# Two rotary attention layers: the output product in plain fp32 in place of three split products

### What is the reference?

```python
# stage 3, x is (16, 128, 256)
q, k = _rope(q, k)
scores = jnp.where(causal, jnp.einsum('bqhd,bkhd->bhqk', q, k) / sqrt(64), -1e30)
attn = jax.nn.softmax(scores, -1)
o = jnp.einsum('bhqk,bkhd->bqhd', attn, v).reshape(B, S, 32 * 64)
x = x + o @ wo                       # wo is (2048, 256)
...
# stage 4
diff = jax.nn.relu(a1 - lam * a2)    # two softmaxes a head
diff = diff / (jnp.sum(diff, axis=-1, keepdims=True) + 1e-06)
out = jnp.einsum('bhqk,bkhd->bhqd', diff, v)
out = out.transpose(0, 2, 1, 3).reshape(B, S, 16 * 128)
return out @ Wo                      # Wo is (2048, 256)
```

### Which lines change?

The output product of both stages becomes four plain fp32 matmuls a step. ScalarE writes the whole attended value to SBUF as fp32 in one copy; VectorE's subtraction is gone, and so are the splits of the output weights. The order of the work on TensorE stays. The other two attention stages (`l0x`, `l1x`) keep the three products.

```diff
-            "wo": Weights(heads(a[:, 8192:12288]), heads(ra(4096, 8192)), heads(ra(8192, 12288))),
+            "wo": Weights(heads(a[:, 8192:12288])),
...
-    n_splits = 0 if L.name == "l1x" else N if L.ctx else N + 1
+    n_splits = 0 if L.name == "l1x" else N
+    whole_out = L.rope
...
-                        if isinstance(i, int) and i == 1 and g == 1 and n_splits > N:
-                            pe.wait_ge(*w_split(n_splits))
...
+                        if whole_out:
+                            for b in range(4):
+                                mm = nc.tensor.matmul(PY[:, 0:D], B.oT32[:, h % 2, b * P:(b + 1) * P], W["wo"].raw[:, h * 4 + b, :],
+                                                      start=(h == 0 and b == 0), stop=(h == N - 1 and b == 3),
+                                                      skip_group_check=True)
...
-                    nc.scalar.activation(B.oT[0][:, g % 2, :], PO[:, :], ACT.Copy).then_inc(oT_high.sem, 1)
+                    if whole_out:
+                        nc.scalar.activation(B.oT32[:, g % 2, :], PO[:, :], ACT.Copy).then_inc(oT_ready.sem, 1)
...
-                if on(4) and not diff:
+                if on(4) and not whole_out:
                     dve.wait_ge(*oT_high(s - 3))
...
-                if on(4) and diff:
-                    dve.wait_ge(*oT_high(s - 3))
-                    nc.vector.tensor_tensor(B.oT[1][:, g % 2, :], PO[:, :], B.oT[0][:, g % 2, :].bitcast(F32),
-                                            ALU.subtract).then_inc(oT_ready.sem, 1)
```

More of the change, by code:

```diff
@@ L117, in weight_plan @@
             "wkv": Weights(grouped(b[:, 6144:8192]), grouped(ra(4096, 6144)), grouped(rb(6144, 8192))),
-            "wo": Weights(heads(b[:, 8192:12288]), heads(ra(6144, 10240)), heads(rb(8192, 12288))),
+            "wo": Weights(heads(b[:, 8192:12288])),
         }
@@ L409, in output @@
                             pe.wait_ge(*oT_ready(s - 4))
-                        if isinstance(i, int) and i == 1 and g == 1 and n_splits > N:
-                            pe.wait_ge(*w_split(n_splits))
                         if h == 0:
                             pe.wait_ge(*y_read(i))
-                        mm = product(nc, PY[:, 0:D], [(parts(lambda t: t[:, h % 2, b * P:(b + 1) * P], B.oT),
-                                                       both(lambda t: t[:, h * 4 + b, :], W["wo"])) for b in range(4)],
-                                     first=(h == 0), last=(h == N - 1), skip_group_check=True)
+                        if whole_out:
[3 more added lines that the diff above has]
+                                                      skip_group_check=True)
+                        else:
+                            mm = product(nc, PY[:, 0:D], [(parts(lambda t: t[:, h % 2, b * P:(b + 1) * P], B.oT),
+                                                           both(lambda t: t[:, h * 4 + b, :], W["wo"])) for b in range(4)],
+                                         first=(h == 0), last=(h == N - 1), skip_group_check=True)
                         if h == N - 1:
@@ L554, in step @@
                     act.wait_ge(*attended(s - 3))
-                    nc.scalar.activation(B.oT[0][:, g % 2, :], PO[:, :], ACT.Copy).then_inc(oT_high.sem, 1)
+                    if whole_out:
+                        nc.scalar.activation(B.oT32[:, g % 2, :], PO[:, :], ACT.Copy).then_inc(oT_ready.sem, 1)
+                    else:
+                        nc.scalar.activation(B.oT[0][:, g % 2, :], PO[:, :], ACT.Copy).then_inc(oT_high.sem, 1)
                 if on(3) and not diff:
@@ L994, in attention @@
         made.update({xT_high: T + 1})
-    made.update({oT_high: G})
+    if not whole_out:
+        made.update({oT_high: G})
     if splits:
@@ L2457, in program @@
         B.qT2 = tuple(chip.over("qko", k * 2 * GW, 2 * GW).rearrange("p (b n) -> p b n", b=2) for k in range(2))
+        B.oT32 = B.qko[:, 4 * GW:6 * GW].rearrange("p (b n) -> p b n", b=2)
         B.pT2 = tuple(chip.over("pT", k * GW, GW) for k in range(2))
```

### Where does the old version spend its time?

One profiled execution on the slowest core, in us unless ns is written; L12 is line 12 of the kernel. 1 busy time (PEld: TensorE's weight loads), 2 busy tenths in 40 slices (PEclk: granted clock), 3 DMA queues, 4 the chain that ended last, 5 costly groups with the idle time before them and its releaser, 6 DMA issues. The chain is left out here.

```text
span 2914.7 us, 55727 instructions
## 1 busy us (share of the span) xinstructions
PE 2321.4 (80%) x17758; PEld 2026.2 (70%) x17882; DVE 1959.1 (67%) x5284; ACT 1656.5 (57%) x5876; POOL 934.1 (32%) x1072
## 2 busy tenths in 40 slices
PE   1221699999969998998479983888888879999966
PEld 1010599999957777777359983777777769999844
DVE  3876466666667777777677773887887846555544
ACT  3221477777656555565237763777777745555521
POOL 0524233333323333333245534444444300010010
PEclk9555799999989999999679996999999989999988
DMA  5002200000000000000347762111111010000000
GB/s 220 23 26 66 88 6 4 5 4 5 2 1 1 0 0 0 0 0 0 138 135 249 250 189 76 16 14 16 14 15 16 4 35 6 5 5 5 4 1 29
DMA packets 64763, 122.05 MB, mean 42 GB/s; under 512 B 11085, under 2 KB 51312, under 8 KB 62520
## 3 DMA queue, kind: packets, MB, share of 16 engines
q0 software_dynamic: 23568, 63.85, 8.1%
q1 hardware_dynamic: 41128, 57.40, 5.6%
HBM read 99.65 MB, written 24.18 MB: 42 GB/s over the span
## 5 line engine op out<-in xcount | busy, mean ns | idle before, releaser
L571 ACT ACTIVATE p<-bank,nm 128x128 f32<-128x128 f32 x1280 | 451.4, 384 | 41.7 <-DVE nm L748 41.1
L944 POOL TENSOR_TENSOR work<-work 128x512 f32<-128x512 f32 x128 | 163.5, 1277 | 626.2 <-DVE work L677 626.2
L146 PE MATMUL bank<-weights_b_r,qko_r 128*128 128x256 f32 x1792 | 290.6, 290 | 0.0
L571 ACT ACTIVATION_READ_ACCUMULATOR p<-bank,nm 128x1 f32 x1280 | 286.7, 224 | 0.0
L386 PE MATMUL bank<-ident,p 128*128 128x128 f32 x1280 | 205.1, 284 | 80.9 <-DVE p L763 36.7
L738 DVE TENSOR_REDUCE nmr<-bank 128x4 f32<-128x512 f32 x384 | 250.5, 679 | 10.1 <-PE bank L369 9.3
L471 PE MATMUL bank<-work,weights_a 128*128 128x128 f32 x2048 | 253.4, 277 | 1.2 <-ACT qko L602 0.7
L471 PEld LDWEIGHTS bank<-work,weights_a 128*128 128x128 f32 x2048 | 248.2, 194 | 7.6 <-ACT qko L602 0.9
L146 PEld LDWEIGHTS bank<-weights_b_r,qko_r 128*128 128x128 f32 x1792 | 244.5, 193 | 0.6 <-DVE qko_r L732 0.4
L386 PEld LDWEIGHTS bank<-ident,p 128*128 128x128 f32 x1280 | 143.2, 142 | 136.9 <-DVE p L796 55.7
L359 PE MATMUL bank<-qko 64*128 64x128 f32 (+1 forms) x2560 | 219.5, 286 | 8.4 <-ACT p L571 4.2
(11 more groups left out here) (393 smaller groups left out, 5920.1 us busy)
## 6 DMA issues: line engine op xcount, KB each, us to landing
moe_out<-work SPq DMA_DIRECT2D x47, 256.0 KB, 2.7
weights_b<-l0a_wg_in SPq DMA_DIRECT2D x1, 2304.0 KB, 11.1
X<-x_in SPq DMA_DIRECT2D x1, 2048.0 KB, 18.4
weights_a<-l0x_wq_in SPq DMA_DIRECT2D x1, 2048.0 KB, 11.9
weights_a<-l0x_wo_in SPq DMA_DIRECT2D x2, 1024.0 KB, 18.8
work<-ctxT_in SPq DMA_DIRECT2D x32, 64.0 KB, 1.8
work<-ctx_in SPq DMA_DIRECT2D x32, 64.0 KB, 1.7
weights_b<-l0f_wq_in SPq DMA_DIRECT2D x1, 2048.0 KB, 8.7
```

The lines of the kernel that those rows point to most:

```text
L146: mm = nc.tensor.matmul(out, x, y, start=(first and n == 0), stop=(last and n == len(ops) - 1), **kw)
L571: e = nc.scalar.activation(B.p[:, h % 2, a, b * P:(b + 1) * P], PSs[a][:, b * P:(b + 1) * P], ACT.Exp, bias=B.nm[:, j:j + 1], scale=sc, ac ...
L944: nc.gpsimd.tensor_tensor(B.qr[:, :], B.t1[:, :], B.t2[:, :], ALU.add).then_inc(q_roped.sem, 1)
```

### How long did it take before?

| | before |
| --- | --- |
| median of 3 runs | 2914.45 us (2912.08 to 2916.14) |
| profiled execution, its own time | 2916.44 us |
| profiled execution, span | 2914.7 us |
| TensorE busy, matmuls | 2321.4 us (80%) |
| VectorE busy | 1959.1 us (67%) |
| ScalarE busy | 1656.5 us (57%) |
| TensorE / VectorE / ScalarE busy, 1000 to 1100 us (`l0f`) | 90.22 / 75.72 / 59.80 us of 100 |
| the same, 2000 to 2100 us (`l1a`) | 83.64 / 79.51 / 73.33 us of 100 |

### What was predicted before the run?

The prediction took `l0f` to be bound by a ring between TensorE and VectorE, and `l1a` by VectorE. It summed +15 - 26 - 8 to about -19 us, giving 2896 us, between 2868 and 2922.

### What happened to the run time?

Change in run time: +0.24%.

| | before | after |
| --- | --- | --- |
| median, nine runs each on one chip | 2915.11 us | 2921.76 us |
| ratio to before, 95% interval | | 1.0024 (1.0014 to 1.0034) |
| profiled execution, span | 2914.7 us | 2921.6 us |
| TensorE / VectorE / ScalarE busy in it | 2321.4 / 1959.1 / 1656.5 us | 2372.4 / 1888.2 / 1646.9 us |

The account below looks back on a forecast made before the run.

Parts of the forecast that it names:

- Stage 3, forecast 15 us slower: In `l0f`, TensorE's longer output product was to lose about 0.24 us a step, 64 steps, 15 us slower.
- sized at 0.24 us a step: TensorE's output product: twelve fp32r matmuls at 1.51 us replaced by eight plain fp32 records at 1.75 us, in each step.
- the ring: In `l0f`, TensorE and VectorE wait for each other in a step of about 8.7 us; product on it, subtraction not.
- the 11.3 us of the forecast: In `l0f`, VectorE's wait for TensorE's second transposes, given as 11.3 us in nine steps.
- Stage 4, forecast 26 us faster: In `l1a`, removing VectorE's subtraction was to gain 0.4 us a step net of what is given back, 26 us.
- There the 0.68 us subtraction is on the path: In `l1a`, VectorE has almost no idle time and TensorE waits for it, so its 0.68 us subtraction sets the time.
- The splits of the weights, forecast 8 us: Output-weight splits stand ahead of the signal releasing the next projections; dropping them was estimated to gain 8 us for both stages.
- The way the forecast gave for the other side: Slower if TensorE binds `l1a` too: both stages lose 0.24 us a step, 31 less 8, about 2937 us; slower 0.18.

### Why was the prediction wrong?

The main cause of the measured outcome, 2915.11 us before and 2921.76 us after, is TensorE's price for the output product. Each of the two stages makes 64 steps, four to a tile of 128 rows, and one output product a step. In stage 3 TensorE and VectorE release each other in turn in every step, a ring that had no slack. Eight plain fp32 records take 0.29 us longer in it than twelve fp32r ones: a tile went from 35.51 to 36.67 us, which is 16.6 us behind the first five steps of the stage. With only the fp32r product put back, and neither VectorE's subtraction nor its splits of the weights, a tile took 35.51 us again and the kernel 2904.54 us (0.9968 of before). What was meant to pay for the product, the subtraction on VectorE, was worth nothing: with it put back into the changed kernel the tiles of the two stages stayed at 36.70 and 34.87 us (36.67 and 34.98 us without it), and with the fp32r product and no subtraction those of stage 4 took 34.77 us, against 34.72 us before.

- **Stage 3, forecast 15 us slower: right.** It measured 16.6 us. The product was sized at 0.24 us a step and measured 0.21; another 0.08 us pass before its first record starts. That VectorE's subtraction lay beside the ring was right too: without it, VectorE waits 1.74 us a copy for TensorE's second transposes of p, where it waited 1.13 us (the 11.3 us of the forecast stand before ten copies, not nine). A plain fp32 matmul runs as two records, and these follow each other after (1.89 - 0.379)/7 = 0.216 us, so it costs 0.43 us. An fp32r one costs 0.126 us on average over the twelve of a step (0.20 us between the first two, 0.12 us between most others), 3.4 times less. Three fp32r matmuls are therefore cheaper here than one plain one, by an eighth (0.378 against 0.432 us). The Trainium skill, page "FP8 and Floating Point Precision", section "TensorE Precision Notes", gives true fp32 four passes through the array. The trace bears that out roughly, with its 3.4.
- **Stage 4, forecast 26 us faster: wrong, it became 3.8 us slower behind the first five steps.** The step that failed is "There the 0.68 us subtraction is on the path". It was read from VectorE having almost no idle time but two waits a tile, and from TensorE waiting for it before the transposes of p. The first reading was wrong: from 1930 to 2210 us, eight tiles, VectorE of the kernel before stood still 45.9 us for ScalarE, in three waits a tile of 1.7 to 2.2 us:

```profile
L699 DVE TENSOR_TENSOR xT_lo<-bank,xT_hi 128x256 fp32r<-128x256 f32 x8 | 3.4, 425 | 13.3 <-ACT xT_hi L516 13.3
L708 DVE TENSOR_SCALAR new_ve<-new_dev 128x1 f32<-128x1 f32 x8 | 1.2, 154 | 14.7 <-ACT v L538 14.7
L843 DVE TENSOR_SCALAR ve<-dev 128x1 f32<-128x1 f32 x8 | 1.2, 154 | 17.9 <-ACT junk L615 17.9
```

The second reading says nothing of the subtraction: those transposes wait for an instruction that stands ahead of it in VectorE's order. Behind the subtraction stands a chain that doesn't start with VectorE: two small products of 128x4 that need the sums of the exponentials. In the two middle steps of a tile the first of them ends when GpSimd's rope add of 128x512 ends, at 1.79 us behind the rope's last sine product of q on VectorE before the change and 1.78 us after, and the second one when GpSimd's next add, of 128x128, ends; in the last step the end of the exponentials comes later than the subtraction; and in the step with the residual VectorE now waits 0.90 us for the longer output product, and that step went from 10.03 to 10.20 us. With GpSimd's add cut to 64 columns, which leaves old values in the other 448 columns of q, the first small product fell from 446 to 148 ns and a tile from 34.98 to 34.08 us. Even then the subtraction cost only 0.19 us a tile, for TensorE and the exponentials are next in line.

- **Where the wait went.** With the subtraction gone, a part of VectorE's wait is shown as busy time: the same 128x4 product takes 0.13 us where no add of GpSimd's runs and 0.89 us beside one, and no idle time is written before it. Its mean went from 294 to 446 ns. The Trainium skill, page "SBUF — State Buffer", section "Who interferes with whom", says that a VectorE instruction with two SBUF inputs contends with a GpSimd instruction that reads SBUF, and calls the contention an exclusive lock in which the order of issue decides who blocks. The trace agrees: the product has two operands in SBUF and ended at 2048.27 us, the add, which had started first, at 2048.25 us; the reciprocal just before it, with one operand, took its usual 0.18 us while the add ran.
- **The splits of the weights, forecast 8 us: right in kind, half the size.** The first five steps became 6.6 and 8.9 us shorter, 15.5 us together. The 8 us are about half of eight pieces at the 1.8 us that the forecast allowed for each. But ScalarE's copy (1.06 us) and VectorE's subtraction (1.22 us) of a piece stood one behind the other ahead of the projections, and while TensorE waited for them its clock fell: in stage 3 some 1.3 us of the 6.6 us were spent at a granted clock of 0.50 (1.2 GHz). With the splits put back alone those steps grew by 6.7 and 9.6 us and the kernel took 2933.98 us.
- **The way the forecast gave for the other side** had TensorE bind stage 4 in every step, 31 us for both stages less 8, 2937 us. That is not what happened: a tile of stage 4 would have lost 0.96 us and lost 0.26 us. The longer product shows in the step with the residual, and in the third step (6.96 to 7.13 us, and 6.97 us with the fp32r product put back), which the last step takes back in part.
- **The sum.** 16.6 + 3.8 - 15.5 = 4.9 us in the two stages, of the 6.9 us between the two spans. The other 2.0 us stand outside them, where nothing was changed, and no run was made for them; the nine runs of each kernel differ among themselves by 6 to 7 us.

One thing stays open. The third and the last step of a tile in stage 4 together took 16.08 us before, 16.19 us after, 16.06 us with the subtraction back, 15.95 us with the splits back and 16.19 us with the fp32r product back, mostly by the last one (9.12, 9.06, 8.93, 8.82 and 9.22 us), and no run here tells why. That is up to 0.25 us a tile, under 4 us in all, and so of the 3.8 us that stage 4 lost only the 0.17 us a tile in the step with the residual, some 2.5 us, are shown to be the product's.

### What carries over to other kernels?

Before an instruction is counted as a gain, ask what the next one on its engine waits for: an engine that is nearly full can still have it for nothing if the instruction behind it ends at a time that another engine sets. Compare the duration of small instructions of one shape across steps; where a 128x4 product takes 0.13 us in one step and 0.89 us in another, a wait is hidden in its busy time. And where three cheap matmuls of split operands are already in use, going back to one plain fp32 matmul pays only for the work of splitting, so it must be known whether that work was on the path: here the one-off split of the weights was, and the split made in every step was not.

### What was not expected of the hardware?

GpSimd's add of 128x512 holds up a VectorE product of 128x4 until it ends, 0.89 us in place of about 0.13, and in this kernel the hold-up costs 0.9 us of every 35 us tile in stage 4 (34.98 us, and 34.08 us with the add cut to 64 columns). A sequence of plain fp32 records starts 0.08 us later behind the transposes than one of fp32r records does (0.437 against 0.356 us from the transposes' start).
